# The attention's tail laid between the FFN groups of the first set; four batches in that set instead of three

**Trace summary.** How to read it: one execution, slowest core, us unless ns; L and a number is a source line. 1 busy time by engine, 2 the same in 40 slices (tenths; PEclk the granted TensorE clock), 3 DMA queues, 4 the chain that set the end, 5 groups by cost and what they waited for, 6 DMA issues and landing times.

```text
span 512.9 us, 6901 instructions
## 1 busy us (share of the span) xinstructions
PE 355.5 (69%) x2069; PEld 252.8 (49%) x2069; DVE 290.9 (57%) x675; ACT 184.7 (36%) x301; POOL 262.8 (51%) x243
## 2 busy tenths in 40 slices
PE   5774967978899969768614766771799886998000
PEld 5442546734456535435313666671688774655000
DVE  1679993656378765766856476230244537787111
ACT  1297744625354535242101434230244431433000
POOL 3000140726313788787887780001777715777773
PEclk9899895879899989897655988785599995999555
DMA  2392001041110221201231132368334433111211
GB/s 59 75 169 42 1 21 41 1 97 30 33 30 5 51 48 26 43 18 32 49 63 34 41 75 55 81 146 184 69 76 99 91 64 68 19 26 39 42 36 25
DMA packets 83665, 28.28 MB, mean 55 GB/s; under 512 B 74806, under 2 KB 81445, under 8 KB 83629
## 3 DMA queue, kind: packets, MB, share of 16 engines
q1 hardware_dynamic: 73634, 19.24, 18.3%
q0 software_dynamic: 7168, 5.43, 5.6%
q10 hardware_dynamic: 2826, 3.16, 2.8%
HBM read 14.10 MB, written 10.51 MB: 48 GB/s over the span
## 4 chain that ended last, share of the span: by engine, by line
POOL 32%; PE 21%; DVE 17%; issue 14%; ACT 7%; SPq 5%; DMA 3%; POOLq 0%; ACTq 0%; DVEq 0%
POOL x_d L482 15%; POOL yg L499 11%; PE ps L1041 7%; PE ps L1022 3%; DVE xg L1546 3%; ACT xg L705 3%; POOL bn_s L463 2%; PE ps L1058 2%; ACT th L549 2%; SPq L277 2%; PE ps L838 2%; POOL ln_s L458 2%; PE ps L897 1%; SPq L334 1%; POOL ln_sq L454 1%
## 5 line engine op out<-in xcount | busy, mean ns | idle before, releaser
L499 POOL DMA_INDIRECT yg<-y_d,y_i x98 | 106.3, 1084 | 90.4 <-DMA y_d<-yb 61.2
L482 POOL DMA_INDIRECT x_d<-xrow,slot_i x98 | 107.9, 1101 | 29.4 <-issue 29.4
L620 ACT ACTIVATE att<-ps 108x744 f32<-108x744 f32 (+1 forms) x56 | 43.4, 791 | 64.6 <-PE ps L886 64.6
L897 PE MATMUL ps<-att,xs 108*64 108x372 f32 (+1 forms) x224 | 53.7, 565 | 11.1 <-DVE o_t L1305 10.3
L1546 DVE TENSOR_TENSOR xg<-ps,xg 64x512 fp32r<-64x512 f32 x29 | 19.8, 684 | 59.8 <-ACT xg L705 59.7
L705 ACT CAST xg<-ps 64x512 fp32r<-64x512 f32 x29 | 16.8, 579 | 89.2 <-PE ps L1022 89.2
L451 POOL TENSOR_TENSOR ln_c<-h_all,ln_s 108x896 f32<-108x896 f32 x4 | 9.1, 2272 | 76.4 <-DVE ln_s L1231 73.9
L1041 PE MATMUL ps<-w_hi,xg 128*128 x116 | 37.5, 346 | 14.2 <-DVE xg L1546 14.0
L886 PE MATMUL ps<-q_s,k_hi 128*108 128x372 f32 (+1 forms) x112 | 44.8, 400 | 1.8 <-DVE q_s L1298 1.8
L886 PE MATMUL ps<-q_s,k_lo 128*108 128x372 f32 (+1 forms) x112 | 40.4, 360 | 0.0
L886 PEld LDWEIGHTS ps<-q_s,k_hi 128*108 128x108 f32 (+1 forms) x112 | 20.8, 186 | 34.0 <-issue 31.4
(11 more groups left out here) (209 smaller groups left out, 736.8 us busy)
## 6 DMA issues: line engine op xcount, KB each, us to landing
xin<-x_d SPq DMA_DIRECT2D x116, 32.0 KB
y_d<-yb SPq DMA_DIRECT2D x29, 128.0 KB, 2.2
xs<-xn_all SPq DMA_DIRECT2D x16, 189.0 KB
db<-dt_d ACTq DMA_DIRECT2D x4, 744.0 KB, 10.9
w_f<-in_L_ffn_w SPq DMA_DIRECT2D x4, 512.0 KB
x_d<-xrow,slot_i POOLq DMA_INDIRECT x98, 2.3
yg<-y_d,y_i POOLq DMA_INDIRECT x98, 2.4
xk<-in_x SPq DMA_DIRECT2D x8, 174.0 KB
```

Of the source, the lines that this page charges most:

```text
L482: nc.gpsimd.indirect_dma_start(x_d, bass.IndirectOffsetOnAxis(ap=slot_i[0:rows, b, k, t:t + 1], axis=0), xrow[0:rows, b, t, :], None).then ...
L499: nc.gpsimd.indirect_dma_start(yg[b % 4][0:rows, k, t, :], None, y_d[b >= PHASES[1][0]], bass.IndirectOffsetOnAxis(ap=y_i[0:rows, b, k, t: ...
L620: nc.scalar.activation(att[n][0:tile_n(j)], ps[0:tile_n(j), 2 * n:2 * n + 2, 0:NQ], ACT.Sigmoid).then_inc(sig_done, 1)
L897: last = nc.tensor.matmul(ps[h * C:(h + 1) * C, 6, 0:NQ], xs[par][0:m, j, 0, :], att[n][0:m, h, :], start=(j == 0), stop=(j == NT - 1))
```

**Old kernel.**

| what | value |
|---|---|
| median of 3 runs | 516.57 us (515.22 to 520.6) |
| the profiled execution's own time | 514.68 us |
| its span in the profile | 512.9 us |
| busy PE, DVE, POOL, ACT | 355.5, 290.9, 262.8, 184.7 us |
| POOL scatters `x_d` (98) | 107.9 us busy |
| POOL gathers `yg` (98) | 106.3 us busy |
| chain that ended last, by engine | POOL 32%, PE 21%, DVE 17%, issue 14%, ACT 7% |
| mean granted PE clock | 0.821 |

**Reference program.**

```
h = token_mixer(x)                          # 742 windows of 9 tokens, softmax over tanh scores
h = h + attention(layernorm(h))             # sigmoid(q k^T) v, one 742 x 742 matrix a batch
h = h + moe(layernorm(h))                   # 16 experts, 2 chosen for each token, hidden 128
# moe: hidden = silu(x w1[e]) * (x w2[e]); out = hidden w3[e]; weighted sum over the two experts
```

**Change tried.**

- The first set takes batches 0 to 3 and the second 4 to 6: 16 and 13 groups.
- POOL issues 11 scatters, not 14, ahead of each `rstd_b` from batch 3 to 6; `rstd_b` of the last batch comes after the scatters of all routed batches but the last one.
- The two steps without attention are gone. What they did is called between groups of the first set, and `normed`, `norm_t`, `x2_out` and `x2_low` of the last batch at the start of the second set.
- On PE the row transposes of the next group, `x_in(g + 1)`, come before the matmuls `hidden(g)`.
- The dense batch's gates and weights, and the reload of its rows, move into or behind the second set. `fill(1)` on SP, which writes zero rows, comes at the end of the first set.
- DVE combines four batches, not three, before the dense products, and batch 4 in the middle of them.

```diff
-PHASES = ((0, 3), (3, NS))
+PHASES = ((0, 4), (4, NS))
-EACH = 2 * NT
+EACH = 11
...
# SP
-                if g == 8:
-                    fill(1)
             for g in range(G0[f + 1] - 5, G0[f + 1]):
                 store_y(g, f)
+                if g == G0[1] - 5:
+                    fill(1)
...
# POOL
-        for b in range(1, NB):
+        for b in range(1, NB - 1):
             if b >= 3:
                 for n in range((b - 3) * EACH, (b - 2) * EACH):
                     scatter_x(n)
             rstd_b(b)
-        for n in range((NB - 3) * EACH, NS * NT * 2):
+        for n in range((NB - 4) * EACH, (NS - 1) * NT * 2):
+            scatter_x(n)
+        rstd_b(NB - 1)
+        for n in range((NS - 1) * NT * 2, NS * NT * 2):
             scatter_x(n)
...
# PE
-        for b in range(NB + 2):
+        for b in range(NB):
             step(b)
+        norm_t(NB - 2)
...
             for g in range(first, end + 2):
+                if g + 1 < end:
+                    x_in(g + 1)
                 if g < end:
                     hidden(g)
                 if g + 1 < end:
                     chosen_by[g + 1] = experts_of(g + 1)
-                    x_in(g + 1)
...
                 if g == 1:
+                    ranks(NS - 2)
+                if g == 2:
+                    back(NB - 1)
+                if g == 3:
+                    gates(NB - 2)
+                if g == 7:
+                    ranks(NS - 1)
+                if g == 9:
                     sum_up(1)
-                if g == 3:
+                if g == 11:
                     tables(1)
...
# DVE
+                if g == 0:
+                    choose(NS - 2)
                 if g == 2:
+                    place_rows(NS - 2)
+                if g == 3:
+                    residual(NB - 1)
+                if g == 4:
+                    logits(NB - 2)
+                    for part in range(0, 4):
+                        route(NB - 2, part)
+                if g == 5:
+                    variance(NB - 1)
+                    for part in range(4, 11):
+                        route(NB - 2, part)
+                if g == 6:
+                    choose(NS - 1)
+                if g == 8:
+                    place_rows(NS - 1)
+                if g == 10:
                     count_blocks(1)
-                if g == 4:
+                if g == 12:
                     read_tables(1)
```

More of the change, by code:

```diff
@@ L144, in build @@
     q_s = pair("q_s", [128, 2 * NQ], F32R)
-    o_t = at("o_t", [C, NWP])
     assert place[0] <= a_end
@@ L150, in build @@
     x2_s = at("x2_s", [128, NWP], F32R)
+    o_t = at("o_t", [C, NWP])
     bn_c = at("bn_c", [TW, NT, C])
@@ L353, in _ @@
         fill(0)
-        sp.wait_ge(h2_ready, NB)
-        store_rows(NB - 1, h2_d, h2_stored)
+        sp.wait_ge(av_done, NB * NT)
         for f, (lo, hi) in enumerate(PHASES):
@@ L363, in _ @@
                     store_y(g - 5, f)
-                if g == 8:
-                    fill(1)
             for g in range(G0[f + 1] - 5, G0[f + 1]):
                 store_y(g, f)
+                if g == G0[1] - 5:
+                    fill(1)
             if f == 0:
+                sp.wait_ge(h2_ready, NB)
+                store_rows(NB - 1, h2_d, h2_stored)
+            else:
                 sp.wait_ge(h2_stored, 32)
@@ L673, in _ @@
         bands_out(NPAIR - 1)
-        for b in range(NB + 2):
+        for b in range(NB):
             step(b)
+        x2_out(NB - 2)
         def spread_weights():
@@ L722, in _ @@
             first, end = G0[f], G0[f + 1]
+            if f:
+                x2_out(NB - 1)
             x_high(first)
             for g in range(first, end + 1):
-                if g == 7:
-                    dispatch_weights(NB - 1)
                 if g + 1 < end:
@@ L732, in _ @@
                     silus(g)
-                if g == 9:
+                if g == 0:
+                    dispatch_weights(NS - 2)
+                if g == 4:
+                    squares(NB - 1)
+                if g == 6:
+                    dispatch_weights(NS - 1)
+                if g == G0[1] + 5:
+                    dispatch_weights(NB - 1)
+                if g == G0[1] + 7:
                     spread_weights()
-                if g == 11:
+                if g == G0[1] + 9:
                     weights_in()
@@ L929, in gates @@
                 pe.wait_ge(rank_sb, b)
+            if b == NB - 1:
+                pe.wait_ge(table_ready, 2)
             pe.wait_ge(x2_ready, b + 1)
@@ L950, in sum_up @@
             else:
-                pe.wait_ge(gate_sb, NB)
+                pe.wait_ge(rank_sb, NS)
             nc.tensor.matmul(ps[:, (4, 7)[f], 0:E], ones[:], last_count[:, f, :], start=True, stop=True
@@ L1034, in hidden @@
                 pe.wait_ge(prod_done, g - 1)
+            if g == 1 or g == G0[1]:
+                pe.wait_ge(x2_ready, NB - 1 + (g > 1))
             for j in range(GRP):
@@ L1047, in prod_in @@
                 pe.wait_ge(pt_sb, g)
+            else:
+                pe.wait_ge(o_sb, NB)
             for j in range(GRP):
@@ L1102, in _ @@
             pe.wait_ge(table_ready, f + 1)
+            if f:
+                norm_t(NB - 1)
             x_in(first)
@@ L1115, in _ @@
                 if g == 1:
+                    ranks(NS - 2)
[6 more added lines that the diff above has]
+                if g == 9:
                     sum_up(1)
-                if g == 3:
+                if g == 11:
                     tables(1)
-                if g == 8:
+                if g == G0[1] + 2:
+                    gates(NB - 1)
+                if g == G0[1] + 6:
                     dispatch_t()
@@ L1496, in _ @@
         pads()
-        for b in range(NB + 2):
+        for b in range(NB):
             step(b)
+        attended(NB - 1)
+        x2_low(NB - 2)
         for k in range(4):
@@ L1573, in _ @@
             first, end = G0[f], G0[f + 1]
+            if f:
+                normed(NB - 1)
+                x2_low(NB - 1)
             x_low(first)
@@ L1581, in _ @@
                     y_out(g - 2)
+                if g == 0:
+                    choose(NS - 2)
                 if g == 2:
+                    place_rows(NS - 2)
+                if g == 3:
+                    residual(NB - 1)
+                if g == 4:
+                    logits(NB - 2)
[5 more added lines that the diff above has]
+                        route(NB - 2, part)
+                if g == 6:
+                    choose(NS - 1)
+                if g == 8:
+                    place_rows(NS - 1)
+                if g == 10:
                     count_blocks(1)
-                if g == 4:
+                if g == 12:
                     read_tables(1)
-                if g == 5:
-                    for part in range(0, 6):
+                if g == G0[1] + 3:
+                    logits(NB - 1)
+                    for part in range(0, 5):
                         route(NB - 1, part)
-                if g == 6:
-                    for part in range(6, 11):
+                if g == G0[1] + 4:
+                    for part in range(5, 11):
                         route(NB - 1, part)
-                if g == 7:
+                if g == G0[1] + 5:
                     dispatch()
@@ L1605, in _ @@
                 finish(0)
-                combine(3)
+                combine(4)
         add(2 * NPE - 2)
@@ L1610, in _ @@
         finish(1)
-        combine(4)
         combine(5)
```

**Outcome.** Change in run time: -6.9%.

The changed kernel takes 481.66 us (median of 4 runs, 479.99 to 487.81) against 515.89 us before; the ratio is 0.9311, 95% interval 0.9228 to 0.9394. Timed a second time beside the last experiment it took 482.79 us, ratio 0.9344 (0.9272 to 0.9417). The first profiled execution was a slower one, with a stretch of attention at a granted clock of 0.72; ratios leave such executions out, so they can differ from the ratio of two medians, and the rows here are from a profile of the same kernel taken with the second timing, span 480.7 us (before: 512.9).

The account below looks back on a forecast made before the run. POOL was taken to bound the kernel twice, by scatters in the attention and gathers at the end. First set's last store near 338 us, 135 us of gathers to 473, and 9.4 us make a span of 482; forecast 484 us, range 471 to 499.

Parts of the forecast that it names:

- POOL's row of gathers sets the end: End of kernel: from about 338 us POOL runs all 98 gathers in one row, 98 x 1.38 = 135 us, until 473.
- The 9.4 us behind it: After the row of gathers: 9.4 us follow the last gather's end, making a span of 482 us.
- the second set is done before the first 56 gathers are: Second set: its 13 groups are done long before the first 56 gathers, so the 98 gathers run without a break.
- the first w1/w2 matmul comes near 256 us: Start of the first set: last twelve scatters end near 248 us, then landing, load and transposes; 256 instead of 281 us.
- the thinner steps: Attention: 11 scatters a step cost 16.9 us; four such steps bring the sixth power from about 245 to about 230 us.
- a group of the first set takes about 5 us: First set: sixteen groups at about 5 us end near 335; inserted routing on DVE takes back the earlier transposes' gain.
- 338 for the first gather: End of the first set: its last store lands near 338 us, and from there POOL runs the gathers.
- the dense batch ends at about the same time: End of kernel: the dense batch waits for four combines, ends about when the span of 482 us does, hides little more.
- mutual waits of PE and DVE might stretch a group to 8 us: First set, slower case: calls between groups cause mutual waits; set ends near 384, time about 533 us; slower given 0.02.

Follow-up runs that it names:

- the last experiment: Interleaving alone: against the kernel before, only the tail moved between the groups (sets 3 and 4, 14 scatters, transposes behind); 504.25 us, ratio 0.9756.

**Why the prediction was right.**

The forecast was 484 us in a range of 471 to 499; the kernel took 481.66 us, ratio 0.9311 (0.9228 to 0.9394).

The main cause: the kernel ends with the gathers on POOL, and the change brings their start forward, from 356.0 us (the first set's, before; its second row started at 426.8) to 335.6 us. The tail of the attention no longer stands ahead of the expert groups but between them, so the first row transposes come at 256.3 us instead of 278.8; with this move alone they came at 255.8. With four batches in the first set all 98 gathers then run in one unbroken row from that set's last store (335.6 us): 135.7 us, and 9.4 us behind them, end at 480.7. Neither half does it by itself. The split alone left the time where it was (0.9943, 0.988 to 1.0006), since its first set ended at 365.0 us and the same row ended at 503.6. Moving the tail alone, with sets, scatters and transposes as before, took 504.25 us (0.9756, 0.9645 to 0.9867): there the second set's 16 groups lasted until 410.0 us and POOL waited 28.7 us for them. With both, and the transposes still in their old place, the ratio was 0.9396 (0.9306 to 0.9486). That last kernel issued 11 scatters a step and the move alone 14; in the changed kernel this number made no difference (no run has the split, the move, 14 scatters and the old place together, so that it makes none there either is argued). Nor is the split the only way to the gain: with sets of 3 and 4 and all else changed, the ratio was 0.9277 (0.915 to 0.9404).

Point by point:

- That POOL's row of gathers sets the end: right, 135 us forecast and 135.7 measured. The 9.4 us behind it run from the start of the last gather, not from its end as the prediction says; that a gather took 1.40 us from start to start, not 1.38, makes up for it. In the four kernels with sets of 4 and 3 the span is the first gather plus 144.3 to 145.7 us.
- That the second set is done before the first 56 gathers are: right, its last copy came at 397.1 us, and the gathers of batch 4 follow near 413.
- That the first w1/w2 matmul comes near 256 us: nearly right in its number (259.5, its transposes 256.3), and the path ran as described: the steps shrank to 16.9 us (the last to 19.2), the power of batch 6 came at 230.9 us, and the twelve scatters behind it landed last. What failed is the worth that the prediction gives to the thinner steps ("With 11 scatters a step costs 11 x 1.4 + 1.5 = 16.9 us", four of which bring that power forward). With 14 scatters put back alone, steps of 21 us and that power at 241.8, the transposes started at 251.8 us and the kernel took 480.31 us (0.9279, 0.9177 to 0.9381). A first set of four batches needs 56 scatters, and what is not issued inside the steps is issued behind them, while PE waits 18.95 us. With 14 a step the 56 were issued by 241.8 us and PE's last wait was for the zero rows, landed at 247.6. The earlier start comes from the two attention-free steps that are gone: counted from batch 2's power (POOL's last one ahead of the first scatter) it came after 117.1 us before, 95.2 in the changed kernel and 93.6 with the move of the tail alone.
- That a group of the first set takes about 5 us, because the inserted routing takes back what the earlier transposes give: too slow. From the first w1/w2 matmul to the last copy the 16 groups took 70.6 us, 4.4 each. With the transposes put back behind the matmuls the first set took 80.6 us from its first transposes, against 73.8, 74.9 and 77.0 in three profiles with the early ones, so they are worth 3.6 to 6.8 us there. That the sum came out at 335.6 us against 338 for the first gather is in part luck: the start was 3.5 us late, the groups 8.4 us short, and the last store 2.5 us longer than allowed for.
- That the dense batch ends at about the same time: it and the combines but the last were done at 464.9 us, 9.8 us before the last gathers landed.
- That mutual waits of PE and DVE might stretch a group to 8 us: the groups with routing between them took up to 7.0 us from copy to copy (275.28 to 282.27), but the mean from copy to copy was 4.0.

What the split is worth beside the other parts stays open: the changed kernel with sets of 3 and 4 took as much as with 4 and 3. Early transposes and 11 scatters together stand in for the split there, and the traces tell their shares. Against the move of the tail alone, 11 scatters instead of 14 bring the start of the groups 13 us forward (80.4 us after batch 2's power instead of 93.6), for a first set of three batches needs 42 scatters and not 56; the groups of the two sets then take 5 us less. These are readings of one trace each; no run changed one of the two alone.

On the cost of one indirect transfer the Trainium skill, in the section "Anatomy of one DMA — SWDGE (gpsimd) path" of "DMA: Bandwidth & Descriptors", gives about 2 us fixed from issue to completion, mostly waiting for the receipt. The trace agrees for the landing, 2.3 us for the scatters before the change and 2.6 for the gathers after it; but the transfers overlap, since a gather starts every 1.3 us, and the row is paced by POOL's 1.0 us and the 0.30 us gap.

**What to carry to other kernels.**

When one engine's queue of fixed-cost transfers ends the kernel, the time is the moment when that queue can start without a further wait plus its length. Find the store that releases its first entry and bring that forward; a split that shortened the last row gave nothing here while the row before it started late. Thinning such transfers out of an earlier phase gave nothing where the next phase needed all of them before its start, and 13 us of earlier start where it needed only some. When one wait is shortened, look which wait ends last then: with 14 scatters a step it was no longer the scatters but the zero rows.

**What the runs showed of the hardware.**

The seventh tile of each batch has 94 rows instead of 108, and its indirect transfer holds POOL longer, not shorter: 1.49 us against 1.00, in scatters and gathers, before and after. The 14 of them in a row of 98 gathers cost about 7 us more than 14 of the others (an estimate, 14 x 0.49). The cause was not tried.

While the dense weights were loaded by four transfers of 744 KB each, the DMA engines were 0.96 busy at 185 GB/s and PE was busy for 14 of 24 us, and in the kernel with the move of the tail alone PE waited 7.2 and 3.7 us for two groups' rows. SP, which loads these rows on its own queue, needed 8.4 us there to issue four loads of 32 KB, where it needed 1.9 us for the four before.
